# Four gather buffers, unrolled experts, a new order of gathers and scatters, and a reordered pipeline fill in a convolution and expert-choice MoE kernel

**Trace summary.** How to read it: one execution, slowest core, us unless ns; L and a number is a source line. 1 busy time by engine, 2 the same in 40 slices (tenths; PEclk the granted TensorE clock), 3 DMA queues, 4 the chain that set the end, 5 groups by cost and what they waited for, 6 DMA issues and landing times. The chain is left out here.

```text
span 516.5 us, 6457 instructions
## 1 busy us (share of the span) xinstructions
PE 367.3 (71%) x1516; PEld 222.0 (43%) x1516; DVE 317.3 (61%) x1073; ACT 274.4 (53%) x586; POOL 163.1 (32%) x151
## 2 busy tenths in 40 slices
PE   2989998999999976720122789998859697470475
PEld 1755665665666644610011344444324343230363
DVE  4478999999999977678888441655706122020354
ACT  3347988889889976766630519355433441410000
POOL 3000000000000000000007767687888888867000
PEclk9989999999999997555555799999969799795655
DMA  3324555554455452330002222343435343333898
GB/s 101 108 79 126 157 183 191 175 206 160 159 180 168 134 166 83 128 114 2 0 0 48 55 71 66 73 82 44 82 43 87 42 83 36 43 32 35 258 386 352
DMA packets 33063, 58.58 MB, mean 113 GB/s; under 512 B 5864, under 2 KB 17296, under 8 KB 33040
## 3 DMA queue, kind: packets, MB, share of 16 engines
q1 hardware_dynamic: 20016, 43.15, 26.4%
q0 software_dynamic: 10368, 8.66, 11.9%
q10 hardware_dynamic: 2656, 6.51, 3.3%
HBM read 28.02 MB, written 23.86 MB: 100 GB/s over the span
## 5 line engine op out<-in xcount | busy, mean ns | idle before, releaser
L374 POOL DMA_INDIRECT picked<-token_rows,gather_idx x64 | 62.1, 971 | 285.1 <-issue 284.8
L652 PE MATMUL psC<-x_pad,tap_diag 128*128 128x392 f32 x256 | 93.1, 508 | 8.8 <-ACT x_pad L533 8.7
L393 POOL DMA_INDIRECT moe_sum<-y_rows,scatter_idx x56 | 88.0, 1572 | 22.4 <-issue 15.2
L956 DVE SCALAR_TENSOR_TENSOR conv<-x_pad,taps_w,conv 128x784 f32<-128x784 f32 x64 | 66.0, 1031 | 0.2
L652 PEld LDWEIGHTS psC<-x_pad,tap_diag 128*128 128x128 f32 x256 | 47.2, 194 | 40.3 <-ACT x_pad L533 7.8
L1249 DVE TENSOR_SCALAR y_T<-psC,b_T 128x256 f32<-128x256 f32 x30 | 13.1, 479 | 75.4 <-PE psC L820 75.4
L820 PE MATMUL psC<-hid,w 128*128 128x512 f32 x120 | 57.9, 635 | 0.6 <-ACT hid L588 0.4
L588 ACT ACTIVATE hid<-psB,b_T 128x512 f32<-128x512 f32 x32 | 21.8, 686 | 41.9 <-PE psB L810 41.5
L510 ACT ACTIVATE ln_tok<-psA,ln_sm 112x128 f32<-112x128 f32 x112 | 40.5, 459 | 2.7 <-DVE ln_sm L948 2.7
L810 PE MATMUL psB<-picked_T,w 128*128 128x512 f32 x64 | 34.9, 673 | 6.3 <-ACT picked_T L568 4.4
L568 ACT ACTIVATE picked_T<-psA 128x512 f32<-128x512 f32 x16 | 9.2, 594 | 56.8 <-PE psA L789 56.8
(11 more groups left out here) (207 smaller groups left out, 658.6 us busy)
## 6 DMA issues: line engine op xcount, KB each, us to landing
token_rows<-rows SPq DMA_DIRECT2D x16, 416.5 KB, 3.0
x_in<-in_x_dram SPq DMA_DIRECT2D x16, 392.0 KB, 3.7
x_res<-in_x_dram SPq DMA_DIRECT2D x16, 392.0 KB, 4.6
moe_sum<-zero_rows SPq DMA_DIRECT2D x16, 392.0 KB, 5.0
x_all<-x SPq DMA_DIRECT2D x16, 392.0 KB, 2.9
out_dram<-act ACTq DMA_DIRECT2D x16, 392.0 KB, 6.3
w<-in_L_ffn_W_dram SPq DMA_DIRECT2D x16, 256.0 KB, 2.9
ln_tok<-moe_sum SPq DMA_DIRECT2D x8, 392.0 KB, 5.6
```

The costliest lines, as they stand in the source:

```text
L374: nc.gpsimd.indirect_dma_start(out=picked[:, q, b, :], out_offset=None, in_=rows_dram, in_offset=bass.IndirectOffsetOnAxis(ap=gather_idx[: ...
L393: nc.gpsimd.indirect_dma_start(out=y_dram, out_offset=at, in_=y_rows[:, q, b, :], in_offset=None, compute_op=ALU.add).then_inc(s_sca[q], 16)
L652: ins = nc.tensor.matmul(psC[:, h, 0:HALF].rearrange("c (h w) -> c h w", w=W), tap_diag[:, n, :], x_pad_v[:, q, y0:y0 + LINES, dx:dx + W], ...
L956: return nc.vector.scalar_tensor_tensor(o, x_pad_v[:, q, y0 + dy:y0 + dy + lines, dx:dx + W], taps_w[:, PE_TAPS + n:PE_TAPS + n + 1], acc, ...
```

**Timings so far.**

| what | value |
|---|---|
| time, median of 3 runs | 518.06 us (517.71 to 518.27) |
| the profiled execution's own time | 518.28 us |
| its span | 516.5 us |
| PE / DVE / ACT / POOL busy, share of the span | 71% / 61% / 53% / 32% |
| first gather issued | 271.86 us |
| last scatter issued | 474.88 us |
| from 330 to 360 us: POOL busy, PE busy | 24.21 us, 27.31 us |
| granted PE clock, mean | 0.841 |

**Task.**

```python
def _L0_conv_ref(x, ...):       # x: (16, 128, 28, 28)
    h = depthwise 3x3(x) + dw_b;  h = relu(bn1(h));  h = prune(h, 4.0)
    h = pointwise 128x128(h) + pw_b;  h = relu(bn2(h));  return prune(h, 0.001)

def _L0_ffn_ref(x, Wr, W1, b1, W2, b2):
    E, F, CAP = (8, 512, 1024)
    logits = x_flat @ Wr                       # 12544 tokens, 8 experts
    probs = softmax(logits, axis=0)
    vals, idx = top_k(probs.T, CAP)            # each expert picks 1024 tokens
    selected = x_flat[idx]
    h = gelu(einsum('ecd,edf->ecf', selected, W1) + b1, approximate=False)
    out_e = einsum('ecf,efd->ecd', h, W2) + b2
    return zeros_like(x_flat).at[idx.reshape(-1)].add(vals * out_e)

x = x + _L0_conv_ref(_ln_c(x), ...)            # layer norm over channels first
t = tokens(x);  t = t + _L0_ffn_ref(_ln_t(t), ...);  return image(t)
```

**Modification.** Six things change together.

- There are four gather buffers: the two old ones, and `x_in` and `x_res`, which the expert stage doesn't otherwise use. One index array with a place for every expert replaces the two pairs of index buffers, and the copies from one to the other are gone.
- POOL's order was G0 G1 G2 S0 G3 S1 G4 S2 G5 S3 G6 S4 G7a S5 G7b S6 S7 (G gather, S scatter, a and b halves). It becomes G0 G1 G2 S0 G3 G4 S1 G5 S2 G6a S3 G6b S4 G7a S5 G7b S6 S7.
- Slot indices are computed three experts ahead, where it was two: expert 4's slot work now stands inside expert 1.
- The expert loops of all engines are unrolled.
- In the fill, PE turns images 1 to 3 one step earlier, and images 1 and 3 go to another PSUM region (`psD`). One DVE tap moves within the steps of the last images and of the fill.
- ACT runs one Sqrt on a single column right after it has issued its loads.

```diff
+BUFS = 4
-        gather_idx = sb("gather_idx", [128, 2, SB], U32)
-        scatter_idx = sb("scatter_idx", [128, 2, SB], U32)
+        slot_idx = sb("slot_idx", [128, E, SB], U32)
+        picked_in = [picked[:, 0, :, :], picked[:, 1, :, :]] + [
+            spare[:, :, :].rearrange("s q n -> s (q n)")[:, 0:SB * ROW].rearrange("s (b r) -> s b r", r=ROW)
+            for spare in (x_in, x_res)]
+        def ln_region(img):
+
+            return row_tiles if isinstance(img, int) and img in (1, 3) else ln_tiles
...
+            def gather(e, half):
+                k = e % BUFS
+                if e >= BUFS and half == 0:
+                    pool.wait_ge(s_pt, (e - BUFS) * 2 + 2)
+                    pool.wait_ge(s_ge, e - BUFS + 1)
                 pool.wait_ge(s_idx, e * 2 + (half + 1))
...
-            def scatter(e, q, use):
-                pool.wait_ge(s_si, e + 1)
-
-                if q == 1 or since(e, 1):
-                    pool.wait_ge(s_sca[1 - q], (use + q) * (16 * SB))
+            def scatter(e):
+                q = e % 2
+                if e >= 1:
+                    pool.wait_ge(s_sca[1 - q], (e + 1) // 2 * (16 * SB))
...
+            for e in range(3):
+                gather(e, 0)
+                gather(e, 1)
+            scatter(0)
+            for e in (3, 4):
+                gather(e, 0)
+                gather(e, 1)
+            scatter(1)
+            gather(5, 0)
+            gather(5, 1)
+            scatter(2)
+            gather(6, 0)
+            scatter(3)
+            gather(6, 1)
+            scatter(4)
+            gather(7, 0)
+            scatter(5)
+            gather(7, 1)
+            scatter(6)
+            scatter(7)
...
+            act.wait_ge(s_cz, 1)
+            nc.scalar.activation(warm[:, :], eps_c[:, :], ACT.Sqrt)
...
+            def turn_x(img, q, use):
+                pe.wait_ge(s_xin[q], use * 16 + 16)
+                for a, tiles in enumerate(BANK_TILES):
+                    if isinstance(img, int) and img in (2, 3):
+                        pe.wait_ge(s_n1, img * 2 + a - 3)
+                    elif since(img, 4):
+                        pe.wait_ge(s_n1, img * 2 + a - 1)
+                    for t in tiles:
+                        ins = nc.tensor.transpose(ln_region(img)[:, t, :], x_in[:, q, t * P:(t + 1) * P], ident[:, :])
+                    ins.then_inc(s_t1, 1)
+
             def step(pair, u):
                 on, img, q, use = image(pair, u, 0)
                 if on:
...
+                    if isinstance(img, int) and img < 4:
+                        if img == 0:
+                            turn_x(0, 0, 0)
+                            turn_weights()
+                        if img < 3:
+                            turn_x(img + 1, 1 - q, use + q)
+                    else:
+                        turn_x(img, q, use)
...
-            expert(1, 1, 0, False, True)
-            with pe.Fori(1, E // 2 - 1) as pair:
-                for q in range(2):
-                    expert(pair * 2 + q, q, pair, True, True)
-            for q in range(2):
-                expert(E - 2 + q, q, E // 2 - 1, False, q == 0)
+            for e in range(1, E):
+                expert(e, e % 2, e // 2, e + 3 < E, e + 1 < E)
...
             def expert(e, q, use, ahead, by_halves=False):
                 if ahead:
-                    slots_a(e + 2)
-                    slots_b(e + 2)
-                    slots_c(e + 2)
-                if since(e, 2):
-                    dve.wait_ge(s_sca[q], use * (16 * SB))
-                if since(e, 2):
-                    nc.vector.tensor_copy(scatter_idx[:, q, :], gather_idx[:, q, :]).then_inc(s_si, 1)
-                if ahead:
-                    dve.wait_ge(s_si, e + 1)
-                    slots_d(e + 2, q, use + 1)
+                    slots_a(e + 3)
+                    slots_b(e + 3)
+                    slots_c(e + 3)
+                    slots_d(e + 3)
```

More of the change, by code:

```diff
@@ L247, in build @@
             "ties_before", "slot_math", "tile_ranks_ready", "slot_ranks", "slots_found"))
-        s_gat, s_sca = [pair_of(f"rows_gathered_h{h}_") for h in range(2)], pair_of("rows_scattered")
+        s_gat = [[sem(f"rows_gathered_h{h}_{k}") for k in range(BUFS)] for h in range(2)]
+        s_sca = pair_of("rows_scattered")
         s_w1, s_w2 = pair_of("w1_loaded"), pair_of("w2_loaded")
@@ L251, in build @@
             "picked_turned", "picked_T_ready", "hidden_sums", "hidden_ready", "out_sums", "out_biased", "out_turned", "out_rows"))
-        s_ge, s_gt, s_si = sem("gate_exp"), sem("gate_ready"), sem("scatter_idx_ready")
+        s_ge, s_gt = sem("gate_exp"), sem("gate_ready")
         s_yl, s_fo = ([sem(f"{name}{k}") for k in range(ENDS)] for name in ("y_loaded", "out_stored"))
@@ L314, in _ @@
                 load_w(q, q)
-            with sp.Fori(0, E // 2 - 1) as pair:
-                for q in range(2):
-                    sp.wait_ge(s_l2, pair * 4 + 2 * q + 2)
-                    load_w(pair * 2 + (q + 2), q)
+            for e in range(2, E):
+                sp.wait_ge(s_l2, (e - 1) * 2)
+                load_w(e, e % 2)
             sp.wait_ge(s_sca[0], 16 * SB * E // 2)
@@ L368, in _ @@
                            allow_small_or_imprecise_dtypes=True).then_inc(s_const, 1)
-            def gather(e, q, half):
+            def gather(e, half):
[3 more added lines that the diff above has]
+                    pool.wait_ge(s_ge, e - BUFS + 1)
                 pool.wait_ge(s_idx, e * 2 + (half + 1))
@@ L374, in gather @@
                     nc.gpsimd.indirect_dma_start(
-                        out=picked[:, q, b, :], out_offset=None, in_=rows_dram,
-                        in_offset=bass.IndirectOffsetOnAxis(ap=gather_idx[:, q, b:b + 1], axis=0),
-                    ).then_inc(s_gat[half][q], 16)
-            def scatter(e, q, use):
-                pool.wait_ge(s_si, e + 1)
-                if q == 1 or since(e, 1):
-                    pool.wait_ge(s_sca[1 - q], (use + q) * (16 * SB))
+                        out=picked_in[k][:, b, :], out_offset=None, in_=rows_dram,
+                        in_offset=bass.IndirectOffsetOnAxis(ap=slot_idx[:, e, b:b + 1], axis=0),
+                    ).then_inc(s_gat[half][k], 16)
+            def scatter(e):
+                q = e % 2
+                if e >= 1:
+                    pool.wait_ge(s_sca[1 - q], (e + 1) // 2 * (16 * SB))
                 for b in range(SB):
@@ L387, in scatter @@
                         pool.sem_inc(s_pool, 1)
-                    at = bass.IndirectOffsetOnAxis(ap=scatter_idx[:, q, b:b + 1], axis=0)
-                    if isinstance(e, int) and e == 0:
+                    at = bass.IndirectOffsetOnAxis(ap=slot_idx[:, e, b:b + 1], axis=0)
+                    if e == 0:
                         nc.gpsimd.indirect_dma_start(out=y_dram, out_offset=at, in_=y_rows[:, q, b, :],
@@ L509, in step @@
                         for t in tiles:
-                            ins = nc.scalar.activation(ln_tok[:, q, t * C:(t + 1) * C], ln_tiles[:, t, :], ACT.Identity,
+                            ins = nc.scalar.activation(ln_tok[:, q, t * C:(t + 1) * C], ln_region(img)[:, t, :], ACT.Identity,
                                                        bias=ln_sm[:, 6, t:t + 1], scale=ln_sm[:, 5, t:t + 1])
@@ L568, in take_turned, with gate_exps @@
                 nc.scalar.activation(picked_T[:, h * HS:(h + 1) * HS], psA[:, h, :], ACT.Copy).then_inc(s_ptc, 1)
-            def gate_exps(e, q, use):
+            def gate_exps(e):
                 for h in range(2):
-                    act.wait_ge(s_gat[h][q], use * (8 * SB) + 8 * SB)
+                    act.wait_ge(s_gat[h][e % BUFS], e // BUFS * (8 * SB) + 8 * SB)
                 if since(e, 1):
@@ L576, in gate_exps @@
                 act.sem_inc(s_act, 1)
-                nc.scalar.activation(gate_e[:, :], picked[:, q, :, ds(C + e, 1)].rearrange("s b a -> s (b a)"),
+                nc.scalar.activation(gate_e[:, :], picked_in[e % BUFS][:, :, C + e:C + e + 1].rearrange("s b a -> s (b a)"),
                                      ACT.Exp, bias=neg_max[:, ds(e, 1)]).then_inc(s_ge, 1)
@@ L589, in gelus, with expert @@
                                          bias=b1_T[:, ds(e * FT + f, 1)]).then_inc(s_gelu, 1)
-            def expert(e, q, use, another):
-                if isinstance(e, int) and e == 0:
+            def expert(e):
+                if e == 0:
                     take_turned(e, 0)
                     gelus(e, 0, range(2))
-                    gate_exps(e, q, use)
+                    gate_exps(e)
                     load_gelu()
@@ L599, in expert @@
                     gelus(e, 1)
-                elif isinstance(e, int) and e == E - 1:
+                elif e == E - 1:
                     gelus(e, 0)
                     take_turned(e, 1)
-                    gate_exps(e, q, use)
+                    gate_exps(e)
                     load_gelu()
@@ L608, in expert @@
                         gelus(e, h)
```

(70 more changed lines are left out.)

**Outcome.** New time over old: 0.9863, so faster.

The changed kernel takes 510.51 us (median of 9 runs, 508.21 to 514.45), beside 518.14 us before (median of 10 runs, 517.02 to 518.88). The ratio is 0.9863, with a 95% interval of 0.9829 to 0.9897: 1.4% faster. The changed kernel's runs spread over 6.2 us, those of the kernel before over 1.9 us. The nine lie in three groups of three: 508.21 to 508.49, 510.22 to 510.57 and 513.85 to 514.45 us. The profiled execution of the changed kernel took 508.47 us, with a span of 506.7 us, so it is one of its faster ones, and its span, 9.8 us shorter than before, shows more than the median gained (7.6 us).

What follows compares the result with a forecast made beforehand. The prediction took POOL's instruction stream to bound the expert stage, with the fill also on the path: 518.06 - 3.2 (filled POOL wait) - 3.0 (fill) = 511.9 us, range 509.0 to 515.5.

Steps and rivals of the forecast that it cites:

- POOL's stream is the bound of the expert stage: From about 304 us to the last scatter, POOL's instruction stream was said to set the time.
- a gather put into its wait saves 3.2 us: Expert 4's gathers, about 10.1 us, fill POOL's 3.50 us idle after expert 3's gathers, saving 3.2 us.
- the usual 0.30 us: POOL's gap between instructions, claimed everywhere in that stretch except the 3.50 and 2.41 us waits.
- Scatter 1 moves to 335.5 us on the old time axis: In POOL's stream, scatter 1 starts near 335.5 instead of 328.68 us, with one gather fewer behind it.
- the rows are ready well before it: Expert 1's rows come 1 or 2 us later than before, well ahead of 335.5 us, costing nothing.
- the sum: The forecast's addition for the whole kernel: 518.06 - 3.2 - 3.0 = 511.9 us.
- The wait before the last scatter stays: POOL's 2.41 us wait before its last scatter remains, since scatter 7 still follows scatter 6 directly.
- The fill gives 3.0 us: Early Sqrt and earlier image turns shorten the fill, part of the path, by 3.0 us in all.
- the table load: A 1.28 us load between the first image's statistics and normalization, claimed to be hidden by the early Sqrt.
- the steady images keep it: The images after the fill were expected to preserve its 3.0 us gain.
- The strongest way to the other side: Expert 4's slot work delays indices and rows over 10 us, unrolled streams hold engines up: about 521 us; slower 0.07.

Runs made afterwards that it cites:

- the expert part alone: The changed kernel with its fill edits undone, against the kernel before: 514.86 us (median of 7 runs), ratio 0.9940.
- the fill part alone: The kernel before plus only the earlier turns, second PSUM region, moved tap and early Sqrt: 514.18 us (median of 10 runs), ratio 0.9943.

**Why the prediction was right.**

The main cause of the measured 7.6 us (518.14 to 510.51) is two shortened stretches of the path, of about the same size: POOL's 3.50 us wait ahead of scatter 1, filled with expert 4's gathers, and the fill. The times show both. With the expert part alone the kernel took 514.86 us, with the fill part alone 514.18 us, and with neither 517.74 us, in the same rounds; the two gains, 2.9 and 3.6 us, add up to 6.4 us unrounded, and both parts together gave 6.2 us there (511.55 us, 4 runs). The rest of the 7.6 us is smaller than the spread of the changed kernel's own runs (6.2 us).

- *POOL's stream is the bound of the expert stage, and a gather put into its wait saves 3.2 us.* Right, and somewhat too small. From scatter 0 to the last scatter instruction the time went from 170.44 to 166.70 us, by 3.74 us. The filled wait is 3.20 us of that (3.50 to 0.30), and 0.50 us came from a wait in the middle of scatter 0, which went from 1.05 to 0.55 us. The forecast had called all gaps there the usual 0.30 us and left this one out. (The last scatter's wait grew by 0.19 us, and the instructions themselves took 0.22 us less.) With only POOL's old order put back, this stretch took 170.67 us, so the other parts of the new expert code (four buffers in themselves, unrolled loops, no index copies) give nothing there without the order.
- *Scatter 1 moves to 335.5 us on the old time axis, and the rows are ready well before it.* Right. It started at 328.86 us, which is 335.7 with the 6.86 us by which expert 3's gathers already stood earlier (315.40 to 308.54). Expert 1's rows were ready 14.0 us after the start of these gathers, 13.0 us before the change, so 1 us later, as the sum had allowed for, and 6.3 us ahead of the scatter.
- *The wait before the last scatter stays.* Right: 2.41 us before, 2.60 us after.
- *The fill gives 3.0 us, the table load included, and the steady images keep it.* Right in size: with added PE work in the fills of both kernels, which kept the granted clock at 1.00 from 28 to 37 us, the changed one started its first gather 3.09 us earlier (267.33 beside 270.42). With the fill part alone and the clock's fall in both profiles it was 2.60 us (269.26 beside 271.86). The fill part alone gained 3.6 us by the medians, with its ratio's interval at 0.9909 to 0.9977. How the 3 us divide between the table load and the earlier turns was not measured.
- *What the sum lacked: the PE clock.* The prediction took the fill's rows as they stood, though PE's work in them ran partly at half clock (0.65 granted between 31 and 34 us). The same changed program gave 508.5 and 515.6 us on one chip. Two of its executions were profiled. In the one of 508.47 us the clock stayed at 1.00 through the fill and in the first expert's middle; in the one of 515.61 us the first convolution took 7.01 us in place of 5.43, the clock fell to 0.50 after PE had idled much of 28 to 31 us, and the first gather came at 272.48 us in place of 267.10. In the first expert, a fall to 0.57 on average over 4 us put scatter 0 at 32.38 us behind the first gather in place of 30.88. The profiled 9.8 us of the faster execution are therefore 3.7 us behind scatter 0, from POOL's order, about 3.1 us of the fill, 1.7 us of the clock in the first expert, and some 1.7 us ahead of the first gather, less 0.4 us at the end. The second 1.7 us is an estimate, what is left of that segment (4.76 - 3.09); it is put down to the clock, and was not measured by itself.
- *The strongest way to the other side, slot work and unrolled streams holding the engines up.* It didn't happen: expert 4's indices were ready 5.3 us before POOL wanted them.

The mechanism was right, and the sum of 6.2 us is close to the 6.46 us between the two kernels with the added PE work (516.20 and 509.74 us). That the median of 510.51 us came as near as 1.4 us to the forecast 511.9 is in part luck: it lies in the middle of three groups of runs of one program, and single runs fell outside the forecast's range on either side (508.21 and, later, 515.61 us), by a cause that the forecast didn't have.

What stays open is what makes the clock fall in one execution and not in the next. The spread comes with the fill part: the kernel with the fill part alone ran from 512.02 to 518.39 us, the one with the expert part alone only from 513.70 to 515.25, and the kernel before from 516.40 to 519.39 in the same rounds. Of the executions without added work only the changed kernel's of 508.47 us was profiled without the fall in its fill; how often each kernel gets it would need more profiles than there are.

**What to carry to other kernels.**

Where one engine's instruction stream bounds a stage, look for its few long waits and move independent work of the same engine into them; here more buffers and unrolled loops around it did nothing in that stage until the order used them. Check that the work moved up has its inputs in time: here two other engines had to compute one expert further ahead, in time that they idled anyway. When a change shifts PE work by a few microseconds near a place where the clock falls, compare segments of several profiles, and keep PE fed once to see what the clock alone is worth.

**What the runs showed of the hardware that was not expected.**

- Added work made a kernel faster: 62 turns of the identity matrix in PE's waits took the kernel before from 517.88 to 516.20 us (ratio 0.9976, 0.9960 to 0.9991).
- One program's executions on one chip differed by 7 us (508.51 and 515.61 us). The profile of the 515.61 us one and that of a 508.47 us one differ in the granted clock, 0.62 and 0.50 against 1.00 in the windows from 31 to 37 us.
- At the very start the record of the granted clock doesn't tell the speed. In the slower execution of the changed kernel it reads 1.00 from 14 to 18 us, while the first 8 matmuls of a convolution take 4.38 us there, and 16 take 5.43 us in the faster one. In the kernel before, too, it reads 1.00 from 13 to 22 us, while the 16 matmuls of the first convolution take 6.55 us and those of the second 5.43.
